# A second set of order tables for a kernel that interleaves four sequences

## The diff under test

All five strings of `ORDER` are replaced: the lanes' steps on TensorE, ScalarE, VectorE, GpSimd and the DMA queue of SyncE come in another sequence. The count of each lane's digits in a string stays what it was, and no instruction, tile or semaphore changes. By its description the tables were made with the issue times of transfers and GpSimd's hold on VectorE counted in. The diff shows the first lines of each table.

```diff
@@ ORDER = dict( @@
-    pe=("01010123201000132103122322303030011210012012000002100120321000201001013210101000120222231201101121130321"
-        "03111221212212231111320102133223033322212223001123233333301012010122001103213323232333333232323330000000"
-        "03000300030013111111021112101011101200202210330000103210212012200000210212202100001211110101021111102323"
...
-    act=("01001102100010322301213211322230020331300010132012010012021022010021010320102121312132131213212123230011"
-        "32022133301012230103231302021010212333033021223313332332303300000010010101031001301001121110012212010021"
-        "22120022112230203013231010323200333203013103000332231131213221111221331101122203323222223231232123333333"
...
-    dve=("01203100010010011020102032111111222222323322333003333301120021031231201012010320101201000111011010123220"
-        "20021112220210201201030101012223322231123322223300300300330030003000001011101001111211111112123211133223"
-        "32223222222223233232300033333330303030330033300330033130110001011111101100112020200000100000001002122020"
...
-    pool=("2100011223330011220000131003001112121122223323323333"),
-    sp=("00001111222233330001011122220133233300000011111212223223333311023032"))
+    pe=("01010120021003213113223022333210001001012012001020100012011020020133003101212031222022121201112031011001"
+        "22322001021231113111102013233032123322312222112003232010310310313232001031323232333213333232323300300000"
+        "30000300101300311110112212012013011030112013012000002120102120010221002120102120000112110103310231110211"
...
+    act=("01001012010003120213312132123232320003100013012012101001201202020213012031021221321021013213121321320011"
+        "32032323111202031103023300212001122330303322233113332323333000000001033010101101010101021110021210212100"
+        "21220203212123023003123023121303200030311030003223313312132211112132113012101322332332222222233323133133"
...
+    dve=("01020100013010000120103111212131312222222221033333033233010021231010301213211210201011001000101010132020"
+        "02211120222200200200013122231312111123232030230323030323002003003001010010010011312123132112113111111133"
+        "22323323322222222222233000333333330330303033003303030001110001011111111010120220000000000100100201002022"
...
+    pool=("0130021122330011220030301010001112121122232322333333"),
+    sp=("00001111222233330000111212220133332300000101111212222233333300112323"))
```

More of the change, by code:

```diff
@@ L102 @@
-    act=("01001102100010322301213211322230020331300010132012010012021022010021010320102121312132131213212123230011"
-        "32022133301012230103231302021010212333033021223313332332303300000010010101031001301001121110012212010021"
-        "22120022112230203013231010323200333203013103000332231131213221111221331101122203323222223231232123333333"
-        "30233303000002033111111110222221220203303300333231110100310222200000000201113003130300121311221110111210"
-        "23213231212321222023233333330333200222133033211111302222233333123"),
@@ L115 @@
-    pool=("2100011223330011220000131003001112121122223323323333"),
-    sp=("00001111222233330001011122220133233300000011111212223223333311023032"))
+    pe=("01010120021003213113223022333210001001012012001020100012011020020133003101212031222022121201112031011001"
+        "22322001021231113111102013233032123322312222112003232010310310313232001031323232333213333232323300300000"
+        "30000300101300311110112212012013011030112013012000002120102120010221002120102120000112110103310231110211"
+        "30231302313231133121303230323222213101202301223013222301230203222321333313002320003121333331231323323311"
+        "12233311121213200003230223003203030032000200203002020303011103001010110333303110111101111212120211112111"
+        "02220133120331021220213221132123322222222332123123333231313230323333030023203231032202323010330031103130"
+        "03103021200122123321002112101012132311322003021121320320303133322000013221312320133010100333031112022132"
+        "2233022223301311131031033102012022123121331231232313232322333233"),
@@ new lines @@
+    act=("01001012010003120213312132123232320003100013012012101001201202020213012031021221321021013213121321320011"
+        "32032323111202031103023300212001122330303322233113332323333000000001033010101101010101021110021210212100"
+        "21220203212123023003123023121303200030311030003223313312132211112132113012101322332332222222233323133133"
+        "00300303330202031113111101222221220233033000333231101100310222202000010001010031303300302112211111111120"
+        "21232131322122230202323030333333332220213333211111302222233331323"),
@@ new lines @@
+    dve=("01020100013010000120103111212131312222222221033333033233010021231010301213211210201011001000101010132020"
+        "02211120222200200200013122231312111123232030230323030323002003003001010010010011312123132112113111111133"
+        "22323323322222222222233000333333330330303033003303030001110001011111111010120220000000000100100201002022"
+        "12222221320330123113303323133230311110231111101111101000100033022210002230021223222222222222002311101013"
+        "33213111113333121333303331313133130232121232001201201002203232222221230303333322131131331313123213202003"
+        "30010002022032300320230102022313303111131131313102000011222222211212320212000310111122320333330333032330"
+        "13112122322000013000011301233333012223020003332121101023101210331123220232120202123131313010313131312131"
+        "22221222231223333333323323233"),
```

## The program it belongs to

```python
def _layernorm(x): m = mean(x); v = var(x); return (x - m) / sqrt(v + 1e-05)

# attention a: 16 query heads, 4 key heads of 8, capped scores, causal
q, k = rope(rms_norm(x @ w_q)), rope(rms_norm(x @ w_k));  v = x @ w_v
scores = tanh(q @ k.T / sqrt(8) / 50) * 50;  y = softmax(causal(scores)) @ v @ w_o
# ffn 0: base + low-rank experts, the two best of 8
result = x @ base_w.T + base_b + 2 * sum_e(weights_e * (x @ A_e @ B_e))
# attention b: 16 heads, rope on half of each head, own layernorm, softmax over all keys
ctx = softmax(q @ k.T / sqrt(8)) @ v;  y = ctx @ W_out + b_out + X
# layer 1 a: delta rule over the 256 tokens, 8 heads of 16
S = S + beta_t * outer(k_t, v_t - k_t @ S);  o_t = q_t @ S
# layer 1 b: projection, causal convolution of 4 taps, gates, scan h = a * h + b, gelu
# ffn 1: for each token an attention among its own 16 heads, then 8 dense experts with gates
att = softmax(einsum('bthd,btgd->bthg', q, k) / sqrt(8));  combined = einsum('btd,edf,bte->btf', h2, We, gate)

x = x + attention_a(_layernorm(x)); x = x + ffn0(_layernorm(x))
x = x + attention_b(_layernorm(x)); x = x + ffn0(_layernorm(x))
x = x + delta(_layernorm(x));       x = x + ffn1(_layernorm(x))
x = x + hawk(_layernorm(x));        x = x + ffn1(_layernorm(x))          # x is (32, 256, 128), fp32
```

## Where the time went without the edit

| | |
|---|---|
| median of 3 runs | 577.97 us (576.63 to 582.4) |
| the profiled execution's own time | 578.5 us |
| span of its slowest core, core 0 | 576.7 us (cores: 569.3 to 576.7) |
| TensorE matmul busy | 478.9 us (83%) |
| VectorE, ScalarE, GpSimd busy | 387.7, 290.8, 65.3 us |
| mean granted TensorE clock of core 0 | 0.884 of full |
| 30 to 72 us: ScalarE busy | 39.12 of 42 us |
| 72 to 110 us: ScalarE busy | 34.65 of 38 us |
| 400 to 560 us: TensorE, VectorE busy | 148.5, 137.1 of 160 us |
| table loads of ScalarE | 19, 1283 ns each |

### Profiler output for the unedited kernel

The page is one execution under the profiler, slowest core; times in us unless marked ns, Lnnn a source line. Parts: engine busy times, 40 slices in busy tenths (PEclk is TensorE's granted clock), DMA queues, the critical chain, the costliest instruction groups (busy, mean ns, idle before and its releaser), DMA issues.

```text
span 576.7 us, 15162 instructions; the slowest of 8 cores (569.3 to 576.7 us)
## 1 busy us (share of the span) xinstructions
PE 478.9 (83%) x6608; PEld 319.3 (55%) x6608; DVE 387.7 (67%) x909; ACT 290.8 (50%) x566; POOL 65.3 (11%) x60
## 2 busy tenths in 40 slices
PE   5748878878796979796867869699989899989987
PEld 3423445543353535465655657577676566757864
DVE  5853435879963854756464814758987888799875
ACT  3779999740465577552314012032247886951120
POOL 8220000110166345100000000000000000000000
PEclk9958989985799999885765678699999999999999
DMA  8753000067005001020211010000000000000001
GB/s 192 224 136 70 1 1 2 2 171 158 2 5 110 2 3 13 19 32 13 23 33 23 13 13 3 5 1 3 0 1 0 1 1 2 0 1 0 2 0 38
DMA packets 34015, 18.98 MB, mean 33 GB/s; under 512 B 19164, under 2 KB 32668, under 8 KB 33244
## 3 DMA queue, kind: packets, MB, share of 16 engines
q1 hardware_dynamic: 33948, 18.00, 14.0%
HBM read 11.18 MB, written 6.72 MB: 31 GB/s over the span
## 4 chain that ended last, share of the span: by engine, by line
PE 42%; DVE 22%; ACT 19%; issue 7%; DMA 7%; SPq 1%; POOL 0%; DVEq 0%; ACTq 0%; POOLq 0%
PE ps L1161 7%; PE ps L906 5%; PE ps L486 3%; PE ps L1191 3%; PE ps L456 3%; ACT arena L502 3%; ACT arena L509 3%; ACT L242 2%; PE ps L347 2%; DVE arena L800 2%; DVE bands L1114 2%; PE ps L344 2%; DMA bands<-q_out 2%; ACT arena L511 2%; PE ps L1171 2%
## 5 line engine op out<-in xcount | busy, mean ns | idle before, releaser
L456 PE MATMUL ps<-bands 128*128 128x256 bf16 (+1 forms) x256 | 46.6, 278 | 25.6 <-ACT arena L502 12.8
L1161 PE MATMUL ps<-bands,const_sb 128*128 128x256 f32 x256 | 64.1, 406 | 2.9 <-DVE bands L1114 2.9
L1161 PEld LDWEIGHTS ps<-bands,const_sb 128*128 128x128 f32 x256 | 51.6, 205 | 12.8 <-DVE bands L1114 4.9
L511 ACT ACTIVATE arena<-ps,eps 128x512 f32<-128x512 f32 x64 | 42.0, 686 | 25.0 <-PE ps L456 24.8
L906 PE MATMUL ps<-arena,bands 32*32 32x16 f32 (+1 forms) x1984 | 36.4, 211 | 18.9 <-issue 13.3
L456 PEld LDWEIGHTS ps<-bands 128*128 128x128 bf16 x256 | 18.3, 101 | 54.8 <-ACT arena L502 23.0
L906 PEld LDWEIGHTS ps<-arena,bands 32*32 32x32 f32 x1984 | 29.6, 134 | 33.9 <-issue 25.9
L822 POOL TENSOR_TENSOR arena<-arena 128x512 f32<-128x512 f32 x32 | 40.4, 1283 | 67.1 <-PE ps L486 37.8
L800 DVE TENSOR_REDUCE arena<-ps 128x2 f32<-128x512 f32 x64 | 41.2, 685 | 6.9 <-PE ps L753 6.6
L1114 DVE TENSOR_TENSOR bands<-arena,ps 128x2048 f32<-128x2048 f32 x16 | 35.8, 2278 | 3.4 <-PE ps L1153 3.4
L1124 DVE TENSOR_TENSOR bands<-VX,ps 128x2048 f32<-128x2048 f32 x16 | 36.5, 2279 | 0.1
(11 more groups left out here) (267 smaller groups left out, 935.2 us busy)
## 6 DMA issues: line engine op xcount, KB each, us to landing
bands<-q_out SPq DMA_DIRECT2D x8, 384.0 KB, 5.1
w_sb<-weights_dram SPq DMA_DIRECT2D x1, 2284.0 KB, 17.6
q_out<-arena SPq DMA_DIRECT2D x8, 192.0 KB, 2.5
bands<-k_out SPq DMA_DIRECT2D x4, 384.0 KB, 5.3
q_out<-arena SPq DMA_DIRECT2D x8, 128.0 KB, 2.4
const_sb<-consts_dram SPq DMA_DIRECT2D x1, 768.0 KB, 10.1
k_out<-arena SPq DMA_DIRECT2D x4, 192.0 KB, 3.0
const_sb<-consts_dram SPq DMA_DIRECT2D x1, 592.0 KB, 7.0
```

The source lines that it names most:

```text
L456: ins = pe.matmul(ps[:, BANK, t * SEQ:(t + 1) * SEQ - lo], KX[:, hk, t * P:(t + 1) * P], QX[:, h, lo:SEQ], start=True, stop=True)
L511: act.activation(PR[:, n % RING, 0:width], scores, ACT.Exp, scale=scale, bias=ZERO)\
L1161: ins = e.matmul(half(t), K("ident"), products[t][:, d * SEQ:(d + 1) * SEQ], start=(k == 0 and d == 0), stop=(d == HD - 1), skip_group_che ...
```

## On the chip

The kernel now needs 5.0% less time.

The new tables take 549.92 us (median of 4 runs, 548.9 to 559.25) against 577.3 us; the ratio is 0.9502, with a 95% interval of 0.943 to 0.9574. The ratio leaves out the run of 559.25 us, in which the cores of one die ran at a lower clock than the others (0.88 to 0.894 against 0.915 to 0.934). The change is nearly 5% faster, and the gain of 27 us is over five times the 5 us that were forecast.

A forecast was written before the change was run, and what follows sets the result against it. Only idle time on each stage's limiting engine could be won, mainly TensorE's 54.9 us between 110 and 400 us. Holds (1 to 2 us), transfers (2 us) and clock (1 to 2 us) summed to -5 us: 573 us, range 564 to 583.

The forecast's parts named there:

- GpSimd's hold on VectorE: GpSimd's work slows VectorE's small casts (605 ns against 180 ns in one stage); only 1 to 2 us reach the end.
- a tenth of the idle time of the middle: From 110 to 400 us TensorE is idle for 54.9 us; the forecast gain of 5 us is a tenth of that.
- The clock: Between 250 and 400 us it is 0.66 and 0.81 of full; fewer gaps keep it up, giving 1 to 2 us.
- VectorE's idle time: VectorE has 9 to 21 us idle in every stretch where GpSimd works, so few of GpSimd's delays reach the end.
- Late transfers: Two waits for the query copies cost TensorE 4.6 us; a better place for them saves perhaps 2 us.
- the full stages at both ends: ScalarE nearly full from 30 to 110 us, TensorE 93% busy from 400 to 560 us; a new order finds little.
- The rival to the other side: Four more ScalarE table switches and a 3 us TensorE gap early in the recurrence make 586 us; slower by over 1%: 0.24.

## Review

### Why the prediction was wrong

The direction was right and the size was not: 573 us with a range of 564 to 583 was forecast, 549.92 us was measured.

**The main cause of the outcome.** The largest part came from the order in one stage, the delta rule with the 3,968 matmuls on 32x32 tiles: with the new order there alone the kernel took 567.12 us against 576.85, and the stage 135.2 us instead of 148.0 (mean of the cores). In it, TensorE's stalls without a semaphore fell from 20.4 to 8.6 us. They stand at borders 256 instructions apart, and they end when a block of 16,384 bytes of instructions has landed. TensorE's active time fell from 119.5 to 117.1 us, with 53.8 instead of 70.0 us at the low clock, and its other idle time, the waits for other engines, rose only from 8.1 to 9.5 us: 11.8 + 2.4 - 1.4 = 12.8 us. The rest came from all other stages: the first and last together gave 6.6 us alone, and attention b's 2.7 us.

**The step that failed** is the sum: "a tenth of the idle time of the middle", 5 us. On the mean of the cores the new kernel is 28.7 us shorter, 19.9 us of them idle time of TensorE and 8.8 us nearly all time in which it worked. The terms:

- The idle time of the middle, 54.9 us by the matmuls' records, was put down to holds and transfers, with a guessed tenth to win. With both traces cut at the ends of attention a, attention b and the delta rule, the time without a matmul between the first and the last of these fell from 22.7 + 29.2 = 51.9 us to 19.3 + 20.9 = 40.2 us on the slowest cores, by 11.6 us. Most of that is the stalls at instruction blocks in the delta rule (20.4 to 9.9 us on the mean of the cores), which the prediction didn't name, though the page before listed 13.3 us of "issue" as what ended the idle time before the small matmuls.
- The clock was taken at 1 to 2 us. The same 6608 matmuls were busy for 474.0 us before and 465.6 after (means of the cores), 8.4 us less, while the time at 1.2 GHz fell from 116.8 to 84.5 us. That all of the 8.4 us are clock is argued from the work being the same; no run separates it.
- GpSimd's hold on VectorE was taken to give back 1 to 2 us. It grew, from 6.7 to about 11.4 us, while the kernel became faster. So these tables don't win by fewer holds, whatever they were made with. As the prediction said of VectorE's idle time, a hold costs little where VectorE has some.
- Late transfers were taken at 2 us, and all of TensorE's waits for transfers did fall by 2.0 us (mean of the cores). But the 4.6 us of waits from which the term was made lie in attention a, before the middle; in attention b another wait for the query copies, of 2.7 us, went away. In attention b's stage, 3.8 us shorter with its order new alone, TensorE's waits for ScalarE fell by more, from 5.8 to 2.5 us.
- A new order was said to find little in the full stages at both ends. The first and the last gave 4.2 and 5.5 us with the new order in them alone. ScalarE lost 2 of 11 table loads in the first, 2 x 1.283 = 2.6 us; in the last, TensorE's waits for VectorE fell from 9.4 to 3.6 us on the mean of the cores of the new kernel. A stage that is 91 to 93% busy has 5 us to give if it is 175 us long.

**The rival to the other side** (more table switches, or a gap in the recurrence and a low clock behind it) named two levers that did move, but both the other way.

**What the runs leave open.** By an estimate from the traces the small matmuls stand less densely in the new order: what groups of 255 instructions fall short of 3.5 us, about the time in which a block comes, sums to 20 to 24 us in the old order and 9 to 17 us in the new one. That would give fewer stalls. Why it has them without more waits isn't reduced to one step. Leaving out 960 of the small instructions in the old order took 8.0 us of stalls away and shortened the stage by only 5.3 us, since waits for VectorE's state copies doubled from 7.7 to 15.5 us on the slowest cores; so the stalls alone aren't the limit. The new order in the first part of the stage alone took 580.38 us against 578.61, and in the rest alone 577.01 us, though the stalls fell by 4.4 and 7.1 us: other idle time took their place. The gain belongs to the order of the whole stage; how the clock's share and the stalls' share depend on each other wasn't separated.

### What to carry to other kernels

Cut two traces at events of the program and not at fixed times before asking where the time went; cuts whose step counts agree also let two orders be spliced, and here the stages shortened nearly independently of each other (26.3 of 28.7 us), while the parts within a stage did not. Idle time that "issue" ends on TensorE among many small matmuls deserves a term of its own: count its places in instructions, and ask what wait stands right behind it. A sum of what an order can give must be worked out over every stage, with the clock as a term, and a hold or a wait counts only where that engine ends the chain.

### What was not expected of the hardware

- Blocks of 256 of TensorE's instructions come 3.2 us apart at best and mostly 3.4 to 4.2 us where they come densely. So the same 128 small matmuls with their weight loads took 1.26 us for one lane of the new kernel, while for another 126 of them took 4.3 us, with a stall of 2.8 us among them:

```profile
325.45 1.26 PE L906 MATMUL ps<-arena,bands 32*32 32x16 f32 x128
289.72 1.16 PE L906 MATMUL ps<-arena,bands 32*32 32x16 f32 x116
293.69 1.58 PE L906 MATMUL ps<-arena,bands 32*32 32x16 f32 x92 [2.81 <-issue]
```

- A wait on a semaphore that has long been reached isn't free on TensorE: each lasts 51 ns in the traces, in a row they follow one another 106 ns apart, and about a thousand of them made the kernel 52 to 59 us longer. The Trainium skill, page "Advanced Engine Details and Errata", section "Network/Comms", gives 50 to 100 ns for a sequencer's reading of a semaphore's value on this chip, which is near to it but not the same operation; the 51 ns lie in that range.
- While GpSimd worked, VectorE's instructions ran over their usual time by 6.7 us in one order and about 11.4 us in the other; a copy with a mean of 290 ns took 1350 ns.
